# Macaron layer on one core: a new order of pieces, dense units that yield, and expert weights stored one tensor per block

## The diff under test

1. The planner's lengths are replaced: nearly all in `WEIGHT`, three in `MOVES`, `KEPT`, and the time from a piece's end to its landing (0.25 to 0.35).
2. `rank` gets a number added for each name of a piece (`SHIFT`), and another one for sequences from 16 on (`SHIFT_LATER`).
3. `unit_for` takes a dense unit only where it could start 1.17 us before any other (`UNIT_HELD`).
4. The groups of expert weights come in fours, followed by two groups of down weights. A turn takes the same block of four experts out of four buffers of the ring, so it waits for four loads.
5. In place of `gu_hi` and `gu_lo`, which hold all blocks of all experts, there are eight tensors `gu`, one for each half (high, low), gate or up, and block. An expert's weights stand in each at the expert's number times 128 columns.
6. `find_experts` is called after a whole piece, the last one ahead of the unit's `gate` that `long_enough` accepts, and no longer inside `up`.

No matmul, no vector instruction and no DMA is added or removed: there are 10813 MATMUL rows, 3288 rows on VectorE, 1191 on GpSimd and 2027 on SyncE before and now. On TensorE's queue the register rows change from 2160 ISA (FUSED_REGOPS) and 1728 REGISTER_ALU (ALU_OP) to 864 and 3024; the 144 TENSOR_LOAD stay. On ScalarE there are 138 ACT_TABLE_LOAD in place of 118: 68 in place of 58 at the silu, 22 in place of 19 and 15 in place of 8 at the two gelus. Of the 32 dense units, two stand ahead of the last pair before, and five now.

```diff
-KEPT = 0.5
+KEPT = 0.39
...
+def weight_groups():
+
+    groups = [("gu", E), ("gu", E + 1), ("dn", E)]
+    for e in range(0, E, 4):
+        groups += [("gu", e + j) for j in range(4)] + [("dn", e), ("dn", e + 2)]
+    n_ffn = len(groups)
+    groups += [("at", a) for a in (K1, Q1, V, G)]
+    groups += [("at2", a) for a in (K2, Q2)] + [("pw", 0)]
+    return groups, n_ffn
+
+
+def four_of(groups, n):
+
+    kind, i = groups[n]
+    return range(n - i % 4, n - i % 4 + 4) if kind == "gu" and i < E else range(n, n + 1)
...
     WEIGHT = dict(
...
-        PE=dict(turn_w=0.5, small=0.4, turnR=0.95, logits=0.75, rank=0.25, turn_tab=0.3, gate=1.36, up=1.36, down=0.89, dense_down=0.89,
+        PE=dict(turn_w=0.45, small=0.4, turnR=0.90, logits=0.62, rank=0.15, turn_tab=0.23, gate=1.31, up=1.31, down=0.87, dense_down=0.87,
...
-    MOVES = dict(wload=0.8, load=1.6, store=1.6, zero_rows=5.5, xload=3.2, ystore=0.85, scatter=1.7, gather=1.7)
+    MOVES = dict(wload=0.8, load=1.6, store=1.6, zero_rows=5.5, xload=3.4, ystore=0.85, scatter=1.87, gather=1.87)
...
+    SHIFT = dict(combine=-0.8, logits=-0.61, gate_bias=-0.46, w_copy=0.76, kv=0.26, load=-0.95, turn_w=0.66, weights=0.51,
...
+    SHIFT_LATER = dict(xtf_lo=-0.95, gather=0.89, xs_hi=0.96, turn_w=-0.12, turnR=-0.96)
+    UNIT_HELD = dict(shared=0, pair=0, dense=1.17)
...
-            piece("wload", n, *[("next", "wload", n - 1)] * (n > 0), *[("turn_w", n - RING_W)] * (n >= RING_W))
-            piece("turn_w", n, ("wload", n), *[("turn_w", n - 1)] * (n > 0), *[("group_p", n)] * pw)
+            piece("wload", n, *[("next", "wload", n - 1)] * (n > 0),
+                  *[("turn_w", four_of(self.groups, n - RING_W)[-1])] * (n >= RING_W))
+            piece("turn_w", n, ("wload", four_of(self.groups, n)[-1]), *[("turn_w", n - 1)] * (n > 0), *[("group_p", n)] * pw)
...
-        best = None
+        ready = []
         r, p = self.next_shared, self.next_pair
         if r < 2 * SEQS and ("xtf_lo", r) in self.ended and ("xtf_hi", r) in self.ended and ("w_copy", 2) in self.ended:
-            best = max(at, self.ended["xtf_lo", r], self.ended["xtf_hi", r], self.ended["w_copy", 2]), ("shared", r, 0)
+            ready.append((max(at, self.ended["xtf_lo", r], self.ended["xtf_hi", r], self.ended["w_copy", 2]), ("shared", r, 0)))
         if p < self.pairs and ("xload", p) in self.ended and ("w_copy", self.n_ffn - 1) in self.ended:
-            start = max(at, self.ended["xload", p], self.ended["w_copy", self.n_ffn - 1])
-            if best is None or start < best[0]:
-                best = start, ("pair", p)
+            ready.append((max(at, self.ended["xload", p], self.ended["w_copy", self.n_ffn - 1]), ("pair", p)))
         d, e = self.next_dense
         if d < len(DENSE) and self.next_shared > DENSE[d] and ("dense_weights", DENSE[d]) in self.ended:
-            start = max(at, self.ended["dense_weights", DENSE[d]])
-            if best is None or start < best[0]:
-                best = start, ("dense", DENSE[d], e)
-        return best
+            ready.append((max(at, self.ended["dense_weights", DENSE[d]]), ("dense", DENSE[d], e)))
+        return min(ready, key=lambda found: found[0] + self.UNIT_HELD[found[1][0]]) if ready else None
...
     def rank(self, p):
+
+        name, key = p
+        n = key[0] if isinstance(key, tuple) else key
+        shift = self.SHIFT.get(name, 0.0)
+        if isinstance(n, int) and n >= SEQS:
+            shift += self.SHIFT_LATER.get(name, 0.0)
+        return self.kind_rank(p) + shift
+
+    def kind_rank(self, p):
 
...
-        landed = end + 0.25
+        landed = end + 0.35
...
-        gu_hi = sb("gu_hi", [P, NE, 2, KT, P], F16)
-        gu_lo = sb("gu_lo", [P, NE, 2, KT, P], F16)
+        gu = [[[sb(f"gu_{hl}{m}{k}", [P, E, P], F16) for k in range(KT)] for m in range(2)] for hl in range(2)]
+        gu_shared = [sb(f"gu_shared_{hl}", [P, SHARED, 2, KT, P], F16) for hl in range(2)]
...
         def blocks_of(n):
             kind, i = groups[n]
             st = staging[n % RING_W]
+            if kind == "gu" and i < E:
+                return [staging[j % RING_W][:, (i % 4) * P:(i % 4 + 1) * P] for j in four_of(groups, n)]
...
         def resident(n):
             kind, i = groups[n]
+            if kind == "gu" and i < E:
+                m, k = i % 4 // KT, i % KT
+                return [gu[hl][m][k][:, i - i % 4:i - i % 4 + 4].rearrange("p e o -> p (e o)") for hl in range(2)]
             if kind == "gu":
-                return [t[:, i].rearrange("p m k o -> p (m k o)") for t in (gu_hi, gu_lo)]
+                return [t[:, i - E].rearrange("p m k o -> p (m k o)") for t in gu_shared]
...
+        def long_enough(step):
+
+            name, key = step
+            if name in ("gate", "up"):
+                kind, i = plan.units[key][:2]
+                return kind != "pair" or not plan.is_quad(i)
+            return name in ("down", "dense_down", "proj", "second", "gproj", "kv", "apply", "out", "turnR")
+
...
             def wload(n):
                 if n >= RING_W:
-                    sp.wait_ge(w_turned, n - RING_W + 1)
+                    sp.wait_ge(w_turned, four_of(groups, n - RING_W)[-1] + 1)
...
                 else:
-                    pe.wait_ge(w_loaded[n % RING_W], loads_of[n])
+                    for j in four_of(groups, n):
+                        pe.wait_ge(w_loaded[j % RING_W], loads_of[j])
...
-            def find_next(g):
-
-                kind, i = plan.units[g + 1][:2] if g + 1 < len(plan.units) else (None, None)
-                if kind == "pair" and 2 * i != stage[plan.stage_of_tile(2 * i)]["tile"]:
-                    find_experts(i)
-
-            def w_of(tensor, e, m, k):
-                return tensor[:, bass.ds(e, 1), m, k].rearrange("p e o -> p (e o)")
+            pe_steps = [step for step in plan.steps if plan.engine[step[0]] == "PE"]
+            found_after = {}
+            for p in range(1, plan.pairs):
+                if 2 * p != stage[plan.stage_of_tile(2 * p)]["tile"]:
+                    at = pe_steps.index(("gate", unit_of_pair[p])) - 1
+                    while not long_enough(pe_steps[at]) and pe_steps[at] != ("gate", unit_of_pair[p - 1]):
+                        at -= 1
+                    found_after.setdefault(pe_steps[at], []).append(p)
+
+            def then_find(name, piece):
+
+                def with_finds(key):
+                    piece(key)
+                    for p in found_after.get((name, key), ()):
+                        find_experts(p)
+                return with_finds
+
+            def w_of(hl, e, m, k):
+                return gu[hl][m][k][:, bass.ds(e, 1)].rearrange("p e o -> p (e o)")
...
                     e = expert_of[i][a]
                     c = slice(a * TOK // n, (a + 1) * TOK // n)
                     xp = xtp[:, i % RING_P, :, c]
-                    if m and a == n - 1:
-                        find_next(g)
-                    last = three(ps[:, c], [(w_of(gu_hi, e, m, k), w_of(gu_lo, e, m, k), xp[:, k], xp[:, KT + k])
+                    last = three(ps[:, c], [(w_of(0, e, m, k), w_of(1, e, m, k), xp[:, k], xp[:, KT + k])
                                             for k in range(KT)])
                 return last
...
             pe.wait_ge(consts_ready, CONSTS)
-            plan.walk(dict(turn_w=turn_w, small=small, turnR=turnR, logits=logits, rank=rank, turn_tab=turn_tab,
-                           gate=gate_, up=up, down=down, dense_down=dense_down, turnA=turnA, proj=proj, second=second_, gproj=gproj,
-                           kv=kv_, z=z, apply=apply, regroup=regroup, out=out_))
+            pieces = dict(turn_w=turn_w, small=small, turnR=turnR, logits=logits, rank=rank, turn_tab=turn_tab,
+                          gate=gate_, up=up, down=down, dense_down=dense_down, turnA=turnA, proj=proj, second=second_, gproj=gproj,
+                          kv=kv_, z=z, apply=apply, regroup=regroup, out=out_)
+            plan.walk({name: then_find(name, piece) for name, piece in pieces.items()})
```

More of the change, by code:

```diff
@@ L181, in __init__ @@
         assert len(self.tables) == self.pairs
-        self.split, self.n_weights, self.n_ffn = split, len(split), n_ffn
+        self.groups, self.n_ffn = weight_groups()
+        self.split, self.n_weights = [kind in ("gu", "at") for kind, _ in self.groups], len(self.groups)
         self.lay_out()
@@ L470, in put @@
             unit = self.unit_now[key] if name == "gate" else self.units[key]
-            weight += 0.12 if unit[0] == "pair" and self.is_quad(unit[1]) else 0.0
+            weight += 0.05 if unit[0] == "pair" and self.is_quad(unit[1]) else 0.0
         if name in self.TABLE and self.table not in self.TABLE[name]:
```

43 lines of the change are left out of this document (21 added, 22 removed).

## The program it belongs to

```python
x = x + 0.5 * ffn(layernorm(x))
x = x + attn(layernorm(x))
x = x + 0.5 * ffn(layernorm(x))

def ffn(h):                                  # 16 experts, 4 groups of 4
    scores = sigmoid(h @ router.T)
    # the 2 best groups by the sum of their 2 best scores, then the 4 best experts in them
    tw = 2.5 * scores[best4] / sum(scores[best4])
    routed = sum over best4 of tw * (silu(h @ gate[e].T) * (h @ up[e].T)) @ down[e].T
    return routed + (silu(h @ sh_gate.T) * (h @ sh_up.T)) @ sh_down.T

def attn(h):                                 # 16 heads of 16, no softmax over tokens
    q = softplus(gelu(h @ q1.T + ..) @ q2.T + ..); k likewise; v, g = gelu(h @ v.T + ..), gelu(h @ g.T + ..)
    out = ((q k^T) v * scale + v) / (q . k.sum() * scale + 256)
    return (out * g) @ p.T + ..
```

## The kernel as it stood

| what | us |
|---|---|
| median of 3 runs (1797.11 to 1799.44) | 1797.33 |
| the profiled execution | 1798.92 |
| its span, first to last instruction | 1797.0 |
| TensorE (PE) busy | 1647.4 |
| VectorE (DVE) busy | 1094.9 |
| GpSimd (POOL) busy | 1041.8 |
| ScalarE (ACT) busy | 912.3 |

### Profiler output for the unedited kernel

The page is one execution under the profiler, slowest core; times in us unless marked ns, Lnnn a source line. Parts: engine busy times, 40 slices in busy tenths (PEclk is TensorE's granted clock), DMA queues, the critical chain, the costliest instruction groups (busy, mean ns, idle before and its releaser), DMA issues.

```text
span 1797.0 us, 39890 instructions
## 1 busy us (share of the span) xinstructions
PE 1647.4 (92%) x12429; PEld 1255.9 (70%) x12429; DVE 1094.9 (61%) x3414; ACT 912.3 (51%) x1388; POOL 1041.8 (58%) x1187
## 2 busy tenths in 40 slices
PE   5766999999999999999999999999999999898998
PEld 4434767767777777777777777777787777676565
DVE  4775465674565656657645654765655776443787
ACT  6323434434675564665656756656566656322111
POOL 3477764677736557737346446355366676733673
PEclk9978999999999999999999999999999999999999
DMA  9637988999856866869467668477577799998452
GB/s 291 226 118 178 242 246 220 238 266 227 214 130 180 197 163 179 196 148 226 109 165 203 150 169 204 105 196 189 131 199 193 191 255 214 247 208 233 149 171 80
DMA packets 502899, 343.39 MB, mean 191 GB/s; under 512 B 333592, under 2 KB 471984, under 8 KB 502704
## 3 DMA queue, kind: packets, MB, share of 16 engines
q1 hardware_dynamic: 456436, 214.92, 49.0%
q0 software_dynamic: 46080, 125.89, 25.0%
q10 hardware_dynamic: 188, 0.03, 0.0%
HBM read 96.37 MB, written 168.82 MB: 148 GB/s over the span
## 4 chain that ended last, share of the span: by engine, by line
PE 40%; POOL 21%; DVE 11%; issue 11%; SPq 7%; DMA 6%; ACT 3%; DVEq 0%; POOLq 0%; ACTq 0%
POOL xd L1480 10%; POOL yg L1494 9%; PE bank L1141 6%; SPq L968 5%; PE bank L994 5%; PE bank L996 4%; PE bank L995 4%; PE bank L1194 4%; PE bank L1156 3%; DMA yg<-yd,idx 3%; PE bank L1084 3%; PE bank L1085 3%; PE bank L1089 3%; DVE xb L1773 2%; PE bank L1145 2%
## 5 line engine op out<-in xcount | busy, mean ns | idle before, releaser
L1480 POOL DMA_INDIRECT xd<-xs,idx x480 | 481.6, 1003 | 452.8 <-DVE idx L1631 140.8
L1494 POOL DMA_INDIRECT yg<-yd,idx x480 | 476.3, 992 | 215.0 <-issue 151.4
L994 PE MATMUL bank<-xtp,gu_hi 128*128 128x128 f16 (+1 forms) x1728 | 372.7, 241 | 26.3 <-DMA xtp<-xd 15.5
L995 PE MATMUL bank<-xtp,gu_hi 128*128 128x128 f16 (+1 forms) x1728 | 371.4, 241 | 0.0
L996 PE MATMUL bank<-xtp,gu_lo 128*128 128x128 f16 (+1 forms) x1728 | 369.5, 240 | 0.0
L1734 DVE SCALAR_TENSOR_TENSOR h<-bank,h 128x512 f32<-128x512 f32 x240 | 165.5, 690 | 284.0 <-PE bank L996 194.2
L1141 PE MATMUL bank<-dn,h 128*128 x1152 | 310.7, 393 | 19.7 <-DVE h L1734 9.9
L1348 ACT ACTIVATE ybuf<-bank 128x512 f32<-128x512 f32 x288 | 171.4, 595 | 292.4 <-PE bank L1141 272.2
L1341 ACT ACTIVATE h<-bank 128x512 f32<-128x512 f32 x240 | 142.2, 597 | 302.3 <-PE bank L1089 160.1
L1141 PEld LDWEIGHTS bank<-dn,h 128*128 128x128 f32 x1152 | 203.3, 192 | 68.3 <-issue 41.1
L1773 DVE SCALAR_TENSOR_TENSOR xb<-yg,comb,xb 128x256 f32<-128x256 f32 x480 | 195.2, 477 | 86.3 <-DMA yg<-yd,idx 86.1
(11 more groups left out here) (238 smaller groups left out, 2768.9 us busy)
## 6 DMA issues: line engine op xcount, KB each, us to landing
yd<-ybuf SPq DMA_DIRECT2D x144, 256.0 KB
yd<-ybuf SPq DMA_DIRECT2D x288, 128.0 KB
xr<-xb SPq DMA_DIRECT2D x30, 512.0 KB
xb<-xr SPq DMA_DIRECT2D x30, 512.0 KB, 5.6
xb<-in_attn_x_dram SPq DMA_DIRECT2D x16, 512.0 KB, 4.6
out_dram<-xb SPq DMA_DIRECT2D x16, 512.0 KB
xd<-xs,idx POOLq DMA_INDIRECT x480
yg<-yd,idx POOLq DMA_INDIRECT x480
```

The source lines that it names most:

```text
L994: pe.matmul(out_ap, a_hi, b_hi, start=(i == 0), stop=False)
L995: pe.matmul(out_ap, a_hi, b_lo, start=False, stop=False)
L1480: pool.indirect_dma_start(out=xd[buffer_of[q]][:, :], out_offset=bass.IndirectOffsetOnAxis(ap=idx[:, r % SEQS, t, k:k + 1], axis=0), in_=x ...
L1494: pool.indirect_dma_start(out=yg[:, half, t % 2, j].bitcast(U32), out_offset=None, in_=yd[buffer_of[q]][:, :], in_offset=bass.IndirectOffs ...
```

## Measured

The kernel now needs 3.1% less time.

| what | us |
|---|---|
| median of 4 runs of the changed kernel (1731.78 to 1743.14) | 1738.94 |
| median of 4 runs of the kernel before (1793.11 to 1799.44) | 1797.22 |
| the profiled execution of the changed kernel; its span | 1731.78; 1729.8 |

The ratio is 0.9685, with an interval of 0.9661 to 0.9708: 58 us less.

A forecast was written before the change was run, and what follows sets the result against it. It took TensorE, busy 92%, as the bound: its unchanged matmuls plus what it loses. Savings of 17 + 15 + 12 + 8 = 52 us off 1797.3 gave 1745 us, range 1712 to 1782.

The forecast's parts named there:

- The start, -17: Before the first pair unit: sequence 0's row numbers come at 42.5 us in place of 61.2, saving 17 us.
- rival 2: At the start, GpSimd waits for roots behind queued weights, first pair at 155 us; saves 15 us, 1782 us; chance 0.16.
- bound of -24: Largest saving at the start, if nothing waits and the 3.4 us from row numbers to scatter go too.
- Register loads, -15: On TensorE, stalls at expert loads inside quads shrink as the loads move behind longer matmuls, saving 15 us.
- The last stage, -12: From 1540 to 1665 us, three more dense units cover waits for late rows: 12 of 21 us saved.
- The other waits, -8: In the middle, new lengths and order save 8 us, a tenth of about 63 us idle and 20 us clock.
- bound of 40: Largest saving for the other waits in the middle: half of the idle and clock time left there.
- At nothing: Priced at zero: 20 more table loads on ScalarE, three fewer dense units behind the last pair, and weights ending later.
- Rival 1: Over the whole kernel, the search's gain carries over in full: 88 us saved, 1709 us; chance 0.18.
- rival 3: ScalarE's 20 added table loads delay products and TensorE, costing 46 us with the clock: 1811 us; chance 0.06.

## Afterwards

### Why the prediction came out as it did

The total was near, 1745 for 1738.94, but it is not the sum that I had worked out: one term was nothing, one too small by far, and one cost was left out. That these nearly cancel is luck.

*The start, -17: right in the changed kernel's trace.* The first pair moved from 162.00 to 145.17, 16.8 us. The steps held to about 1 us up to the row numbers: I had put the low half at 20 (21.26), the turn at 20.5 (21.36), the scores 9 us later (9.4), the row numbers at 42.5 (43.62), the first scatter about 19 earlier (17.0). The roots that I feared for rival 2 were never late, so the 2 us taken off for them were not lost: the 17 came out by two misses that cancel. The bound of -24 was added up wrongly, as 18.7 and 3.4 make 22. That the start then counts in full at the end is the weak part: taking it away cost 25 us, and giving it to another order brought none. In both runs the waits behind it changed too (evictions are 13.9 us in the first, against 3.1 in the changed kernel), so what the start is worth by itself stays open; it can't be told apart from the order that follows.

*Register loads, -15: wrong.* The count of the stalls was good, and the step from stalls to time failed: "the time is TensorE's matmuls, which the change leaves as they are, plus what TensorE loses" took every microsecond lost on the busiest engine for one of the kernel. On the kernel before, 16 to 21 us of stalls went and the time stayed; in the changed kernel 15 to 21 came back and the time stayed. The page had a hint that I didn't use: on the chain that ended last in the kernel before, TensorE had 40% of the time, not 92 (shares of the span by engine, the kernel before and the changed kernel):

```profile
PE 40%; POOL 21%; DVE 11%; issue 11%; SPq 7%; DMA 6%; ACT 3%; DVEq 0%; POOLq 0%; ACTq 0%
```

```profile
PE 54%; POOL 15%; DVE 14%; issue 8%; ACT 3%; DMA 3%; SPq 2%; DVEq 0%; POOLq 0%; ACTq 0%
```

A chain is one of several that may be nearly as long: with the loads put back, at the same time as the changed kernel, TensorE has 43% of it and GpSimd 25%. I read from it only that TensorE's own stalls need not be what the rest waits for; the runs decide it. The Trainium skill (Perfetto Trace Analysis, section Optimization Strategies) advises to speed up the engines on the critical path when the matmul engine waits for them. No engine was made faster here, so no run tests it in full; what they show is on its side: the waits for late rows, products and evictions (7.2 us before, 3.1 now) fell with the new order, and the queue's breaks alone were worth nothing.

*The last stage, -12: near in size, wrong in which waits.* Late rows in the last stage fell by 8 us (11.2 to 3.1) and the clock rose to full, as put; without the dense units the late rows stayed away (4.5 us), so they went through the order. The dense units are worth 17 us, mostly by filling waits for evictions, of which I had none in the sum.

*The other waits, -8: far too small.* With the added ranks behind the first pair and the hold on dense units the time falls from 1801.85 to 1763.77, 38 us, with the late start kept; the hold of 1.17 was not run by itself, so what part of it is in this is open. The idle time of TensorE between first and last pair fell by 37 us, of which the queue's breaks, worth nothing, are 7. Another 14.8 us of that stretch went as busy time at a higher clock, and no run separates the two. The bound of 40, half of all waits, was near what happened. I took a tenth because an order doesn't show which wait goes; but ranks that were chosen by a search have been chosen for just this.

*At nothing: half right.* No cost of the 20 added table loads shows, though no run changes them alone: VectorE's products waited 31.6 us for a silu between first and last pair, and 42.3 before (the kernel before, then the changed one).

```profile
DVE h L1734 <- ACT h L1341: 42.3, 17, 6.1
```

```profile
DVE h L1784 <- ACT h L1391: 31.6, 18, 6.7
```

What did rise is VectorE's wait for the scores, from 7.1 us to 36.2; it is not a product that waits there. The rule of the Trainium skill (ScalarE: Activation LUTs, section What ACT_TABLE_LOAD costs) that a switch also pays for a drain is not borne out: 68 loads have 11.6 us of idle time before them, 0.17 each, and 10.4 of it is for TensorE. The tail was not free. I had counted units there and 10 us of cover for the last gather, and not looked at what the new ranks do to VectorE's order: 12.8 us of new waits, of which some 8 could be had back, by the medians.

*The rivals.* Rival 1, the search's gain in full (1709), is the one whose mechanism came nearest: the order brought nearly all. It didn't reach its price since registers gave nothing and the tail took some back. Rivals 2 and 3 are out by the first pair at 145 and the products that wait less for a silu.

What stays open is what paces the middle. Orders in which lengths and ranks were not chosen together, with or without the early start, lie between 1797 and 1829 us, and no single wait explains the difference: late products, evictions and rows all move together. No experiment took GpSimd's or VectorE's work away.

### What to carry to other kernels

A stall on the busiest engine is worth something only if what comes next on that engine is ready; look what it waits for a few pieces later before pricing the stall, and test it with one edit that removes or adds the stall alone. With an in-order list schedule that keeps several engines waiting for each other, parts don't add: lengths alone, ranks on the old lengths, and ranks for the start alone gave 4, 32 and 26 us of loss by the ratios, and together some 57 of gain, so price a searched order as a whole and by its waits. Then read its last stretch by itself, since a rank that helps in the middle can stand in the way at the end.

### What the runs showed of the hardware

The 144 loads of registers took 0.541 us in the median before and 0.538 now, with longest ones of 1.73 and 1.77 us, and yet they lost 28.7 us on the array in one place and 3.9 in the other (27.0 and 5.9 by the second count): what a load costs the array depends on where it stands. The matmuls ahead of it are not all of that, as those 72 that I added in the middle of a quad lost about 0.17 us each, where the 53 at the last expert of an `up` had lost about 0.45, and both stand behind 128x128 matmuls; why they lost less was not looked into. And the spread of one kernel's runs, 1731.78 to 1743.14 us for the changed one, is larger than most parts that were tested here: a single profile against a single profile would have given 67 us for a gain of 58.
